# Conditioned residual, one core: four engines' programs unrolled, all biases picked before the first sample, indices read in sixteens

### What is the reference?

```python
def reference(x, itok_B_0_15, itok_B_0_31, L0_cond_weights, L1_cond_weights, L1_cond_biases):
    # x (128, 128, 2048); indices (128,); weights (16, 128, 128), (32, 128, 128); biases (32, 1, 128)
    W = L0_cond_weights[itok_B_0_15]
    x = x + jnp.einsum('bct,bcd->bdt', x, W)
    w, b = L1_cond_weights[itok_B_0_31], L1_cond_biases[itok_B_0_31]
    return x + jnp.einsum('bct,bcd->bdt', x, w) + jnp.transpose(b, (0, 2, 1))
```

### What does the change do?

TensorE keeps its loop. SyncE, GpSimd, VectorE and ScalarE are written out for all 128 samples, with constant addresses and waits. GpSimd reads 16 indices of each kind ahead of a turn, makes only the two maps of a sample and signals once for both. The biases of all samples are made before the first one: a broadcast transfer lays the indices on 32 partitions, VectorE compares them with a row number, TensorE transposes the bias table and multiplies it by the resulting one-hot matrix, and VectorE copies the 128 columns out. TensorE's first `combine` and ScalarE's and VectorE's samples wait for that copy. VectorE no longer waits for `right_done` before it copies a map, TensorE no longer for `both_ready` after the first sample, nor either of the two consumers for a sample's bias.

```diff
@@ -42,11 +43,15 @@
...
-        bias_b = sb("bias_b", [C, SLOTS])
+        cond_rep = sb("cond_rep", [S1, B], int32)
+        row = sb("row", [S1, B], int32)
+        onehot = sb("onehot", [S1, B])
+        biasT = sb("biasT", [S1, C])
+        bias_of = sb("bias_of", [C, B])
...
-        map0_ready = sem("map0_ready")
-        map1_ready = sem("map1_ready")
+        row_ready = sem("row_ready")
+        onehot_ready = sem("onehot_ready")
+        turned = sem("turned")
+        biasT_ready = sem("biasT_ready")
+        picked = sem("picked")
+        maps_ready = sem("maps_ready")
...
@@ -75,141 +85,131 @@
         x_loaded = [sem(f"x_loaded{q}") for q in range(PAIRS)]
         stored = [sem(f"stored{q}") for q in range(PAIRS)]
 
-        def starts(b):
-            return isinstance(b, int) and b == 0
-
         block = ctx.enter_context(nc.Block())
 
         @block.sync
         def _(sp):
             sp.dma_start(w0T_sb[:, :, :], w0T).then_inc(w0_loaded, LOAD)
             sp.dma_start(w1_sb[:, :, :], w1).then_inc(w1_loaded, LOAD)
-            for q in range(PAIRS):
-                sp.dma_start(xt[:, 2 * q:2 * q + 2, :], x_pairs[:, q, :, :]).then_inc(x_loaded[q], LOAD)
-            with sp.Fori(1, TURNS) as turn:
-                for q in range(PAIRS):
-                    sp.wait_ge(stored[q], turn * LOAD)
-                    sp.dma_start(xt[:, 2 * q:2 * q + 2, :],
-                                 x_pairs[:, bass.ds(turn * PAIRS + q, 1), :, :]).then_inc(x_loaded[q], LOAD)
+            for q in range(B // 2):
+                slot = q % PAIRS
+                if q >= PAIRS:
+                    sp.wait_ge(stored[slot], LOAD * (q // PAIRS))
+                sp.dma_start(xt[:, 2 * slot:2 * slot + 2, :], x_pairs[:, q, :, :]).then_inc(x_loaded[slot], LOAD)
 
         @block.gpsimd
         def _(pool):
             nc.gpsimd.memset(ident[:, :], 0.0).then_inc(zeroed, 1)
+            nc.gpsimd.iota(row[:, :], [[0, B]], base=0, channel_multiplier=1).then_inc(row_ready, 1)
             pool.wait_ge(zeroed, 1)
             nc.gpsimd.affine_select(out=ident[:, :], in_=ident[:, :], compare_op=ALU.not_equal, fill=1.0, base=0,
                                     pattern=[[-1, C]], channel_multiplier=1).then_inc(ident_ready, 1)
             pool.wait_ge(ident_ready, 1)
             pool.wait_ge(cond_loaded, LOAD)
-            pool.wait_ge(bias_loaded, LOAD)
             pool.wait_ge(w0_loaded, LOAD)
             pool.wait_ge(w1_loaded, LOAD)
-
-            def pick(b, s):
-                i0 = nc.values_load(cond_sb[0:1, 0, bass.ds(b, 1)], engines=[mybir.EngineType.Pool], min_val=0, max_val=S0 - 1,
-                                    skip_runtime_bounds_check_because="conditions index the maps")
-                i1 = nc.values_load(cond_sb[0:1, 1, bass.ds(b, 1)], engines=[mybir.EngineType.Pool], min_val=0, max_val=S1 - 1,
-                                    skip_runtime_bounds_check_because="conditions index the maps")
-                nc.gpsimd.tensor_tensor(map0T[:, s % 2, :], w0T_sb[:, bass.ds(i0, 1), :], ident[:, :],
-                                        ALU.add).then_inc(map0_ready, 1)
-                nc.gpsimd.tensor_tensor(map1[:, s % 2, :], w1_sb[:, bass.ds(i1, 1), :], ident[:, :],
-                                        ALU.add).then_inc(map1_ready, 1)
-
-                nc.gpsimd.tensor_copy(bias_b[:, s:s + 1], bias_sb[:, bass.ds(i1, 1)]).then_inc(bias_ready, 1)
-
-            for s in range(SLOTS):
-                if s >= 2:
-                    pool.wait_ge(combined, s - 1)
-                pick(s, s)
-            with pool.Fori(1, TURNS) as turn:
+            for turn in range(TURNS):
                 first = turn * SLOTS
+                _, i0 = nc.values_load_multi_w_load_instructions(
+                    cond_sb[0:1, 0, first:first + SLOTS], engines=[POOL], min_val=0, max_val=S0 - 1,
+                    skip_runtime_bounds_check_because="conditions index the maps")
+                _, i1 = nc.values_load_multi_w_load_instructions(
+                    cond_sb[0:1, 1, first:first + SLOTS], engines=[POOL], min_val=0, max_val=S1 - 1,
+                    skip_runtime_bounds_check_because="conditions index the maps")
                 for s in range(SLOTS):
-                    pool.wait_ge(combined, first + (s - 1))
-                    pick(first + s, s)
+                    b = first + s
+                    if b >= 2:
+
+                        pool.wait_ge(combined, b - 1)
+                    nc.gpsimd.tensor_tensor(map0T[:, b % 2, :], w0T_sb[:, bass.ds(i0[s], 1), :], ident[:, :], ALU.add)
+                    nc.gpsimd.tensor_tensor(map1[:, b % 2, :], w1_sb[:, bass.ds(i1[s], 1), :], ident[:, :],
+                                            ALU.add).then_inc(maps_ready, 1)
 
         @block.tensor
         def _(pe):
+
+            pe.wait_ge(bias_loaded, LOAD)
+            pe.wait_ge(ident_ready, 1)
+            nc.tensor.matmul(comb[0][0:S1, 0:C], bias_sb[:, :], ident[:, :], start=True, stop=True).then_inc(turned, 1)
+            pe.wait_ge(onehot_ready, 1)
+            pe.wait_ge(biasT_ready, 1)
+            nc.tensor.matmul(comb[1][:, 0:B], biasT[:, :], onehot[:, :], start=True, stop=True).then_inc(picked, 1)
+
             def combine(b, p):
-                pe.wait_ge(map0_ready, b + 1)
-                pe.wait_ge(map1_ready, b + 1)
+                pe.wait_ge(maps_ready, b + 1)
                 nc.tensor.matmul(comb[p][:, 0:C], map0T[:, p, :], map1[:, p, :],
                                  start=True, stop=True).then_inc(combined, 1)
 
-            def product(b, s, turn):
+            def product(b, s, turn, begins):
                 if s % 2 == 0:
                     pe.wait_ge(x_loaded[s // 2], (turn + 1) * LOAD)
-                pe.wait_ge(both_ready, b + 1)
-                if not starts(b):
+                if begins:
+                    pe.wait_ge(both_ready, 1)
+                else:
+
                     pe.wait_ge(left_out, b)
                 nc.tensor.matmul(left[:, 0:CHUNK], both[:, s % 2, :], xt[:, s, 0:CHUNK], start=True, stop=True)
                 nc.tensor.matmul(left[:, CHUNK:HALF], both[:, s % 2, :], xt[:, s, CHUNK:HALF],
                                  start=True, stop=True).then_inc(left_done, 1)
-                if not starts(b):
+                if not begins:
                     pe.wait_ge(right_out, b)
                 nc.tensor.matmul(right[:, 0:CHUNK], both[:, s % 2, :], xt[:, s, HALF:HALF + CHUNK], start=True, stop=True)
                 nc.tensor.matmul(right[:, CHUNK:HALF], both[:, s % 2, :], xt[:, s, HALF + CHUNK:T],
                                  start=True, stop=True).then_inc(right_done, 1)
 
-            combine(0, 0)
-
-            def group(turn, last):
+            def group(turn, begins, ends):
                 first = turn * SLOTS
                 for s in range(SLOTS):
-                    if not (last and s == SLOTS - 1):
-                        if not starts(first + s):
-
-                            pe.wait_ge(both_ready, first + s)
+                    if not (ends and s == SLOTS - 1):
                         combine(first + s + 1, (s + 1) % 2)
-                    product(first + s, s, turn)
-
-            group(0, False)
+                    product(first + s, s, turn, begins and s == 0)
+
+            pe.wait_ge(bias_ready, 1)
+            combine(0, 0)
+            group(0, True, False)
             with pe.Fori(1, TURNS - 1) as turn:
-                group(turn, False)
-            group(TURNS - 1, True)
+                group(turn, False, False)
+            group(TURNS - 1, False, True)
 
         @block.vector
         def _(dve):
-            def copy_map(b, p):
+            dve.wait_ge(row_ready, 1)
+            dve.wait_ge(rep_loaded, LOAD)
+            nc.vector.tensor_tensor(onehot[:, :], cond_rep[:, :], row[:, :], ALU.is_equal).then_inc(onehot_ready, 1)
+            dve.wait_ge(turned, 1)
+            nc.vector.tensor_copy(biasT[:, :], comb[0][0:S1, 0:C]).then_inc(biasT_ready, 1)
+            dve.wait_ge(picked, 1)
+            nc.vector.tensor_copy(bias_of[:, :], comb[1][:, 0:B]).then_inc(bias_ready, 1)
+
+            def copy_map(b):
+
                 dve.wait_ge(combined, b + 1)
-                nc.vector.tensor_copy(both[:, p, :], comb[p][:, 0:C]).then_inc(both_ready, 1)
-
-            copy_map(0, 0)
-
-            def group(turn, last):
-                first = turn * SLOTS
-                for s in range(SLOTS):
-                    b = first + s
-                    if not (last and s == SLOTS - 1):
-                        if not starts(b):
-
-                            dve.wait_ge(right_done, b)
-                        copy_map(b + 1, (s + 1) % 2)
-                    dve.wait_ge(bias_ready, b + 1)
-                    dve.wait_ge(left_done, b + 1)
-                    nc.vector.tensor_scalar(xt[:, s, 0:HALF], left[:, :], bias_b[:, s:s + 1], None,
```

(51 more changed lines are left out.)

### What does the profiler show before the change?

How to read it: one execution, slowest core, us unless ns; L and a number is a source line. 1 busy time by engine, 2 the same in 40 slices (tenths; PEclk the granted TensorE clock), 3 DMA queues, 4 the chain that set the end, 5 groups by cost and what they waited for, 6 DMA issues and landing times.

```text
span 645.2 us, 5659 instructions
## 1 busy us (share of the span) xinstructions
PE 511.0 (79%) x1280; PEld 236.1 (37%) x1280; DVE 201.6 (31%) x256; ACT 152.8 (24%) x136; POOL 127.9 (20%) x391
## 2 busy tenths in 40 slices
PE   1999798787987867987778889778897787888971
PEld 0444343333443333433333334333343343333430
DVE  0344333322322323323223333232333232323320
ACT  0233222222322223222222222221222222312220
POOL 2222211112112112112121121121211211112100
PEclk9999988999989999889998898998999998989997
DMA  8999999999999999999999999999999999999996
GB/s 358 411 429 425 427 428 427 426 429 427 428 428 427 428 427 427 428 428 427 428 428 427 428 428 427 428 428 428 427 428 428 427 428 428 427 428 428 427 427 258
DMA packets 35259, 271.71 MB, mean 421 GB/s; under 512 B 2225, under 2 KB 2226, under 8 KB 2226
## 3 DMA queue, kind: packets, MB, share of 16 engines
q1 hardware_dynamic: 17696, 137.37, 50.5%
q10 hardware_dynamic: 17554, 134.24, 49.2%
HBM read 137.38 MB, written 134.22 MB: 421 GB/s over the span
## 4 chain that ended last, share of the span: by engine, by line
DMA 77%; PE 18%; ACT 2%; issue 1%; SPq 0%; another core or an unknown queue 0%; ACTq 0%
DMA xt<-in_x_dram 44%; DMA out_dram<-xt 34%; PE left L143 5%; PE left L144 4%; PE right L148 4%; PE right L149 4%; ACT xt L206 2%; PE comb L134 1%; SPq L92 0%; ACTq L211 0%; SPq L86 0%; SPq L85 0%; ACTq L205 0%; ACTq L210 0%
## 5 line engine op out<-in xcount | busy, mean ns | idle before, releaser
L188 DVE TENSOR_SCALAR xt<-left,bias_b 128x1024 f32<-128x1024 f32 x128 | 164.3, 1283 | 326.6 <-PE left L144 323.7
L206 ACT ACTIVATE xt<-right,bias_b 128x1024 f32<-128x1024 f32 x128 | 142.5, 1113 | 424.1 <-PE right L149 424.0
L143 PE MATMUL left<-xt,both 128*128 128x512 f32 x256 | 144.4, 647 | 102.7 <-DMA xt<-in_x_dram 102.7
L112 POOL TENSOR_TENSOR map0T<-w0T_sb,ident 128x128 f32<-128x128 f32 x128 | 58.2, 454 | 485.5 <-issue 407.2
L144 PE MATMUL left<-xt,both 128*128 128x512 f32 x256 | 142.4, 640 | 0.0
L148 PE MATMUL right<-xt,both 128*128 128x512 f32 x256 | 137.5, 620 | 4.8 <-ACT xt L206 4.8
L149 PE MATMUL right<-xt,both 128*128 128x512 f32 x256 | 131.3, 595 | 0.0
L143 PEld LDWEIGHTS left<-xt,both 128*128 128x128 f32 x256 | 39.7, 196 | 113.9 <-DMA xt<-in_x_dram 100.8
L148 PEld LDWEIGHTS right<-xt,both 128*128 128x128 f32 x256 | 51.5, 204 | 76.1 <-issue 49.0
L134 PEld LDWEIGHTS comb<-map,map0T 128*128 128x128 f32 x256 | 48.9, 192 | 74.1 <-issue 60.6
L144 PEld LDWEIGHTS left<-xt,both 128*128 128x128 f32 x256 | 51.9, 203 | 65.9 <-issue 65.9
(11 more groups left out here) (2 smaller groups left out, 0.1 us busy)
## 6 DMA issues: line engine op xcount, KB each, us to landing
xt<-in_x_dram SPq DMA_DIRECT2D x64, 2048.0 KB, 38.2
out_dram<-xt ACTq DMA_DIRECT2D x64, 2048.0 KB, 31.5
w_sb<-in_w_dram SPq DMA_DIRECT2D x1, 2048.0 KB, 9.4
w0T_sb<-in_w0T_dram SPq DMA_DIRECT2D x1, 1024.0 KB, 4.9
cond_sb<-in_conds_dram ACTq DMA_DIRECT2D x1, 1.0 KB
bias_sb<-in_bias_dram ACTq DMA_DIRECT2D x1, 16.0 KB, 9.5
```

Of the source, the lines that this page charges most:

```text
L112: nc.gpsimd.tensor_tensor(map0T[:, s % 2, :], w0T_sb[:, bass.ds(i0, 1), :], ident[:, :], ALU.add).then_inc(map0_ready, 1)
L143: nc.tensor.matmul(left[:, 0:CHUNK], both[:, s % 2, :], xt[:, s, 0:CHUNK], start=True, stop=True)
L188: nc.vector.tensor_scalar(xt[:, s, 0:HALF], left[:, :], bias_b[:, s:s + 1], None, ALU.add).then_inc(left_out, 1)
L206: nc.scalar.activation(xt[:, s, HALF:T], right[:, :], ACT.Identity, bias=bias_b[:, s:s + 1]).then_inc(right_out, 1)
```

### What were the times without the change?

| | before |
|---|---|
| median of 3 runs | 648.29 us (647.83 to 648.33) |
| profiled execution: its time, its span | 646.94 us, 645.2 us |
| granted TensorE clock, mean | 0.957 |
| PE busy (matmul) | 511.0 us, 79% |
| DVE busy | 201.6 us, 31% |
| ACT busy | 152.8 us, 24% |
| POOL busy | 127.9 us, 20% |
| DMA packets, bytes, mean rate | 35259, 271.71 MB, 421 GB/s |
| x loads: share of 16 DMA engines' span | 50.5% |
| stores: share of 16 DMA engines' span | 49.2% |
| instruction queues: packets, MB | 9, 0.11 |
| chain that ended last: DMA, PE, ACT | 77%, 18%, 2% |

### Did it help?

About level: a run takes 0.46% less time than it did.

| | before | after |
|---|---|---|
| median (lowest to highest) | 647.71 us (646.70 to 648.44), 10 runs | 644.25 us (643.62 to 646.09), 10 runs |
| ratio to before | | 0.9954, 95% interval 0.9943 to 0.9964 |
| profiled execution: its time, its span | 646.94, 645.2 us | 644.25, 642.5 us |
| instructions recorded | 5659 | 3912 |
| instruction queues: packets, MB | 9, 0.11 | 12, 0.14 |

The kernel is faster by about 3 us, 0.46%. The forecast was no change. The times of most kernels here lie in two groups 1 to 2 us apart (before 646.70 to 647.00 and 647.59 to 648.44, after 643.62 to 644.31 and 645.76 to 646.09), so that a median shifts with the share of each: the medians differ by 3.5 us, the lower groups by 2.8 and the upper ones by 2.0.

What follows compares the result with a forecast made beforehand. The prediction took the transfers to bound the kernel and summed 648.3 us, plus 0.5 for code and indices, minus 0.4 for the gap, to 648.4 us, with a range of 647.3 to 650.2.

Steps and rivals of the forecast that it cites:

- the base of the sum: The time taken for the kernel before, 648.3 us, to which the forecast's terms were added.
- That the transfers bound the kernel: From the third slice to the last but one, transfers move 425 to 429 GB/s; loads, stores, queues and order stay unchanged.
- That all the change removes lies off that path: Bias copies, single index reads and several waits removed lie off the transfers' path; no term in the sum.
- The gap at 633 us: Before the last store's issue, DMA engines half idle for a microsecond; a later first store may fill it, 0.5 us at most.
- The start: First product, begun at 15.70 us before, comes 1 to 3 us later, after index reads; the transfers do not notice.
- Longer programs: Unrolled programs, if fetching costs three times the 0.11 MB of before, add some 0.5 us, an estimate.
- The strongest way to the other side: Code fetch behind 2 MB transfers stalls ScalarE or VectorE in last pair: 651 us; slower by over 0.2% had chance 0.14.

### Why was the prediction wrong?

The forecast was 648.4 us, range 647.3 to 650.2, with 0.77 for no change; 644.25 us were measured, ratio 0.9954. Of the 4.1 us between them 0.6 us is the base of the sum: it took 648.3 us for the kernel before, by three runs, where ten have 647.71. The rest is what the change did.

- **That the transfers bound the kernel** held: 427 to 428 GB/s in the middle before and after, and the loads and stores were left as they were.
- **That all the change removes lies off that path** is the step that failed. It was argued from the engines' idle time: GpSimd busy a fifth of the span, transfers of 31 to 38 us that hide a pair's products. But the instructions touch the transfers themselves. One of the 16 DMA engines, by the 16 steps in which a transfer reports, has packets of 310 to 345 ns among its packets of 309, the more the more instructions the sequencers carry out, on SyncE and on GpSimd alike. What these packets take over 309 ns, the stretch, sums up between 60 and 620 us to 6.70 us in the kernel before and to 3.62 us after, as the change leaves 3912 instructions of 5659. The last load landed at 621.45 us instead of 624.52 and the last store at 641.97 instead of 644.71, though the other 15 engines ended a little later than before (640.85 against 639.90 us). This is the main cause of the gain. The direct proof is an empty counting loop on SyncE, which moves no data and was put into the kernel before: 2,688 register and branch instructions more, no packet more on the instruction queues, no load held back (SyncE still waited for all 56 stores), and the kernel took 649.96 us against 647.8, 2.5 us more by its ratio of 1.0038 with an interval of 1.0024 to 1.0052, with a stretch of 10.76 us. An empty loop of 1,911 instructions on GpSimd, likewise in the kernel before, gave ratio 1.0029 (1.0016 to 1.0042), 1.9 us more, and a stretch of 8.61 us. Only the size is not closed: the loops weigh 1.0 to 1.6 ns of stretch an instruction, and the 1,589 that the change leaves out between 60 and 620 us weigh 1.9.
- **Which part of the change brought how much.** By their ratios to the kernel before, the kernel before with its four programs written out and nothing else gains 0.18% (646.31 us), the changed kernel with its indices read one by one 0.41% (645.31 us) and the changed kernel 0.46% (644.25 us). That is about 1.2 us from unrolling, which also saves ScalarE seven table loads of 1.28 us, 1.5 us from the biases made up front with the merged signals and dropped waits, and 0.3 us from reading sixteen at a time. The intervals are 0.1 to 0.2% to either side, so the last is not told from nothing, and the 1.1 us between the medians of the last two comes mostly from the way their times fall into two groups over 1 us apart (644.21 and 644.24 us among the five of the one, 645.76 to 646.09 us among the ten of the other).
- **The gap at 633 us**, a microsecond in which the transfers of the kernel before ran at half their rate, was said to be worth 0.5 us at most, filled by a later first store. It was put ahead of the last store's issue at 633.19 us, but it lies around it (213 GB/s from 633.0 to 633.5 us, 197 to 634.0). It did close (393 GB/s from 633 to 634 us, 205 before), but the first store was only 0.39 us later (27.53 against 27.14 us). With the empty loop on SyncE in the kernel before, the gap grew until one engine worked alone for 2 us, though the first store was no later: the gap is what the other 15 do while the slow one finishes the last load.
- **The start.** The first product was put 1 to 3 us later. It came 0.10 us later (15.80 us), because its data landed only at 15.75 us (15.65 before), though the first map came 1.11 us later (13.14 us). No time hung on it, as forecast.
- **Longer programs** were said to cost 0.5 us by bytes at the mean rate. 0.14 MB were fetched, not 0.33. By bytes that is nothing, but a fetch goes to one DMA engine: in the changed kernel with an empty loop on SyncE the lag of the slow engine jumped twice by about 0.7 us behind such a fetch.
- **The strongest way to the other side** was a code fetch that stalls ScalarE or VectorE in the last pair. None did: the last pair took 8.4 us from its first product to its store, 8.6 before.

The Trainium skill, DMA: Bandwidth & Descriptors, says under "iDMA fabric — 4 AXI ports for 8 engines, asymmetric across TPBs", within an explanation that it calls unconfirmed, that a bulk load runs at the pace of its slowest engine; the trace agrees, with 15 parts of the last load of the kernel before by 619.71 us and the 16th at 624.52. The same page of the Trainium skill, under "Why a DMA increments its semaphore by 16 and not by 1", says that the engines finish independently and the semaphore counts them, which is what makes the lag readable here; the trace agrees, with one engine's share of 0.06 to 0.08 from 640 to 644 us between the 15th step of the last store at 639.90 and the 16th at 644.71.

What stays open is whose traffic meets that engine. All times here were taken with the instructions being recorded, and no run has the recording off, so it may be the program's own doing or that of the recording, and in the second case the gain would not be seen without it. The Trainium skill, NOTIFIC — the notification-queue block, says under "Constraints, capacities, measured rates" that emitting an implicit record costs the engine that emits it no cycles; what a record costs a DMA engine no run here shows.

### What carries over to other kernels?

In a kernel that the transfers bound, a transfer is as late as its slowest DMA engine: look whether the DMA share at the end falls to 0.06, one engine of 16, and for how long, before the engines' idle time is called free. Fewer instructions on idle engines were worth about 1 to 2 ns each here, so unrolling and merging pay by microseconds only where thousands go. Ask first whether the gain is there without the recording.

### What did the runs show of the hardware?

- With the instructions being recorded, instructions that touch no memory cost transfer time: of stretched packets 1.2 ns (3.13 us for some 2,600) and 1.6 ns (4.06 us for 2,600, between an execution of the quicker group and one of the slower) for each register or branch instruction of the empty loops on SyncE, and 1.0 ns on GpSimd.
- By the steps of the transfers, nearly all of it fell on one of 16 DMA engines. Its lag grew evenly from about 208 us on, 0.011 us a microsecond at 8.8 instructions a microsecond, to 6.5 us, about a fifth of the 31.5 us that a store takes to land.
- An 8 KB instruction packet set its DMA engine back by about 0.7 us in two cases, 0.31 for itself and 0.4 for the slower data packet behind it, where a data packet of the same size takes 0.31.
- One iteration of the empty loop took about 245 ns on SyncE (24 of them from 578.7 to 584.6 us), though its two instructions are shown with 33 and 45 ns.
